# Self-attention pipeline: the fourth score of each step moves behind the product with the values

**Trace summary.** The page is one execution under the profiler, slowest core; times in us unless marked ns, Lnnn a source line. Parts: engine busy times, 40 slices in busy tenths (PEclk is TensorE's granted clock), DMA queues, the critical chain, the costliest instruction groups (busy, mean ns, idle before and its releaser), DMA issues.

```text
span 1454.6 us, 20011 instructions
## 1 busy us (share of the span) xinstructions
PE 1331.9 (92%) x6891; PEld 774.2 (53%) x6891; DVE 946.3 (65%) x1541; ACT 782.0 (54%) x1019; POOL 783.4 (54%) x421
## 2 busy tenths in 40 slices
PE   8999988888888888899999878999999999999996
PEld 6776533333333333336777554444443578888885
DVE  7665667777778878743645557788886295444343
ACT  4221356666766666665666545667776533232331
POOL 4332357777677667663665247555667967501011
PEclk9999799999999999999999998999999999999999
DMA  7464212222222232114555386589774347010100
GB/s 279 173 219 158 81 48 67 81 74 81 85 70 73 68 103 64 41 45 166 197 187 192 105 253 189 159 223 260 213 224 153 124 155 273 1 58 1 58 30 29
DMA packets 95276, 184.07 MB, mean 127 GB/s; under 512 B 15300, under 2 KB 17732, under 8 KB 94664
## 3 DMA queue, kind: packets, MB, share of 16 engines
q1 hardware_dynamic: 95176, 182.77, 39.5%
HBM read 113.24 MB, written 68.42 MB: 125 GB/s over the span
## 4 chain that ended last, share of the span: by engine, by line
PE 37%; issue 30%; DVE 13%; POOL 11%; ACT 5%; DMA 3%; SPq 0%; POOLq 0%; DVEq 0%; ACTq 0%
PE self_ps_o L1810 8%; PE self_ps_s L1762 6%; DVE self_neg_max L2231 6%; PE self_ps_t L91 6%; POOL cross_partial L846 5%; PE self_ps_s L91 4%; PE self_ps_t L1785 3%; PE self_ps_t L1795 2%; PE self_ps_t L1799 2%; ACT self_probs L1977 2%; PE self_ps_o L91 1%; POOL cross_out L853 1%; PE self_ps_t L1887 1%; POOL f_down_lo L905 1%; DMA scratch_cv<-m_v 1%
## 5 line engine op out<-in xcount | busy, mean ns | idle before, releaser
L2231 DVE TENSOR_REDUCE self_neg_max<-self_ps_s 128x1 f32<-128x512 f32 x512 | 323.0, 683 | 113.7 <-PE self_ps_s L1762 113.7
L1977 ACT ACTIVATE self_probs<-self_ps_t 128x1024 f32<-128x1024 f32 x256 | 248.6, 1021 | 111.1 <-PE self_ps_t L1785 108.1
L2104 POOL TENSOR_TENSOR self_partial<-self_probs 128x1024 f32<-128x1024 f32 x64 | 156.8, 2469 | 156.7 <-ACT self_probs L1977 156.7
L1762 PE MATMUL self_ps_s<-self_k_stack,self_q_stack 48*128 48x512 f32 x512 | 175.3, 443 | 39.8 <-DVE self_neg_max L2231 33.4
L935 DVE TENSOR_REDUCE cross_minima<-self_ps_s 128x32 f32<-128x512 f32 x256 | 162.5, 682 | 28.9 <-PE self_ps_s L522 23.8
L1810 PE MATMUL self_ps_o<-self_probs,self_v 128*32 128x512 f32 x1024 | 139.8, 618 | 22.9 <-DVE self_first L2247 11.9
L2104 POOL TENSOR_TENSOR self_partial<-self_partial,self_probs 128x1024 f32<-128x1024 f32 x64 | 156.9, 2471 | 4.1 <-ACT self_probs L1977 2.9
L707 ACT ACTIVATE cross_probs<-self_ps_t 128x1024 f32<-128x1024 f32 x128 | 125.6, 1020 | 49.9 <-PE self_ps_t L545 48.3
L1762 PEld LDWEIGHTS self_ps_s<-self_k_stack,self_q_stack 48*128 48x128 f32 x512 | 76.7, 191 | 126.2 <-DVE self_neg_max L2231 115.7
L91 PE MATMUL self_ps_t<-f_y_hi,f_up_hi 128*128 128x512 f32 x352 | 137.4, 390 | 0.5 <-DVE f_y_lo L1001 0.5
L91 PE MATMUL self_ps_t<-f_y_lo,f_up_hi 128*128 128x512 f32 x352 | 137.0, 389 | 0.0
(11 more groups left out here) (300 smaller groups left out, 2723.2 us busy)
## 6 DMA issues: line engine op xcount, KB each, us to landing
self_q_stack<-scratch_q SPq DMA_DIRECT2D x192, 64.0 KB, 2.2
self_k_stack<-scratch_k SPq DMA_DIRECT2D x192, 64.0 KB, 2.2
cross_q_stack<-scratch_cq SPq DMA_DIRECT2D x48, 256.0 KB, 4.8
cross_k_stack<-scratch_ck SPq DMA_DIRECT2D x48, 256.0 KB, 6.8
scratch_q<-parts SPq DMA_DIRECT2D x8, 1024.0 KB, 4.0
scratch_k<-parts SPq DMA_DIRECT2D x8, 1024.0 KB, 4.0
scratch_ck<-m_parts SPq DMA_DIRECT2D x16, 512.0 KB, 3.5
scratch_cq<-m_parts SPq DMA_DIRECT2D x16, 512.0 KB, 3.2
```

Source lines behind the costliest of these rows:

```text
L1762: pe.matmul(bank[:, :], q_stack[rows, h % SLOTS, pair, n * P:(n + 1) * P], k_stack[rows, h % SLOTS, pair, :], start=True, stop=True).then_ ...
L1977: act.activation(probs[:, st % PB, 2 * pair:2 * pair + 2, :], slot[:, :, :], ACT.Exp, scale=SCALE).then_inc(turn_read, 1)
L2104: pool.tensor_tensor(total, former if c == 1 else total, probs[:, st % PB, heads, :], ALU.add).then_inc(added, 1)
L2231: dve.tensor_reduce(neg_max[:, h % 2, col:col + 1], bank[:, :], AX_X, ALU.max, negate=True).then_inc(scores_read, 1)
```

**Old kernel.**

- time, median of 3 runs: 1458.81 us (1454.9 to 1459.77)
- the profiled execution, its own time: 1456.49 us
- its span, granted clock: 1454.6 us, 0.974
- PE busy: 1331.9 us, 92%
- DVE busy: 946.3 us, 65%
- ACT busy: 782.0 us, 54%
- POOL busy: 783.4 us, 54%
- L2231 DVE, reads of the scores: 512 of 683 ns; idle before them, on PE's scores, 113.7 us
- L1762 PE, the scores: 512 of 443 ns; idle before them 39.8 us, 33.4 of it on DVE's reads
- L1810 PE, the products: 1024 of 618 ns; idle before them 22.9 us

**Task.**

```python
q = rope((x @ Wq.T).reshape(b, t, 2 * H, HD)); k = rope(...); v = (x @ Wv.T).reshape(b, t, H, 2 * HD)
...
p1 = softmax(einsum('bthd,bshd->bhts', q1, k1) * scale);  o1 = einsum('bhts,bshd->bthd', p1, v)
p2 = softmax(einsum('bthd,bshd->bhts', q2, k2) * scale);  o2 = einsum('bhts,bshd->bthd', p2, v)
attn = o1 - lam * o2
rms = rsqrt(mean(attn * attn, axis=-1, keepdims=True) + EPS)
attn = attn * rms * gamma * (1.0 - LAMBDA_INIT)
return attn.reshape(b, t, H * 2 * HD) @ Wo.T
```

**Patch.** In each step TensorE now issues the first two uses behind the first shifted pair, as before, but only the third one behind the second pair; the fourth (and the fifth, where there is one) comes behind the product with the values. VectorE's program is unchanged: it reads the first two, forms the quotient where one is due, reads the rest, and then combines or finishes.

```diff
@@ pe, the loop over the steps
                     for pair in range(2):
                         if st < STEPS:
                             shifted(st, pair)
-                        for key in uses[st][2 * pair:2 * pair + 2]:
+                        for key in uses[st][2 * pair:2 + pair]:
                             run(key)
                     if st in rms_of:
                         g = rms_of[st]
...
                             sums(key[1])
                         else:
                             product(*key[1:])
-                    for key in uses[st][4:]:
+                    for key in uses[st][3:]:
                         run(key)
```

**Estimate beforehand.** The prediction took TensorE and VectorE to bound each other in turn in the self-attention. Its terms, -15, +9, +23 and +4 us, summed to +21 us, giving 1480 us, with a range of 1461 to 1498 us.

**After the run.** Run time went up by 7.8%.

The changed kernel takes 1574.98 us (median of 4 runs, 1565.21 to 1579.06) against 1459.29 us (4 runs, 1454.9 to 1464.85): 1.078 times as long, 95% interval 1.074 to 1.082. The profiled execution spans 1563.0 us, and the mean granted clock of TensorE is 0.899, where it was 0.974.

The account below looks back on a forecast made before the run.

Parts of the forecast that it names:

- the late combine of two halves on VectorE: VectorE, behind the late fourth read: the 0.87 us combine is pushed ahead of the next reads, perhaps 0.3 us in 14 groups, +4 us.
- The finish: VectorE, behind the late fourth read: holds up two reads, the quotient and the product, 1.4 to 1.9 us in 14 groups, +23 us.
- The gain of a plain step: Self-attention: a plain step gives about 0.25 us of VectorE's 0.47 us idle time, some 60 steps, -15 us.
- The steps in which TensorE also forms the sums: Self-attention steps c = 1: put at zero, neither gain nor loss.
- The fourth score adding itself behind the quotient: 30 steps whose product waits for the quotient: the fourth score comes behind it, about 0.3 us each, +9 us.
- The rival: From the experiments, not the prediction: TensorE's new order brings the cost by itself, wherever combine and finish stand; no chance given.

**Why the prediction was wrong.**

The change put each step's fourth score behind the product with the values. It was forecast to make the kernel slower, 1480 us with a range of 1461 to 1498 us; it takes 1574.98 us instead of 1459.29 us. The side was right, the size was not, and the step that failed is that the whole sum was made of waits at full speed: TensorE's clock had no term in it. A second step failed too: the late combine of two halves on VectorE was put at 0.3 us and cost over 1 us each time.

**The main cause is TensorE's clock.** From 200 to 550 us of the span the mean granted clock was 0.99 before and 0.78 after. The changed kernel's TensorE stands still longer in one piece ahead of the product that needs VectorE's quotient: 1.39 us, and mostly 2.05 or 2.51 us where VectorE's last instruction on the output (the finish) came in between, against 0.79 us before. In the step behind the combine it now also stands still for 0.93 us ahead of a score. Between 200 and 740 us the clock fell to 1.2 GHz 24 times, each time during such a wait or within 2 us of its end: 12 times at 2.05 to 2.70 us, 4 times at 1.39 us, 8 times at 0.93 us. In 16 of the 24 it stayed there for more than 10 us, and there a plain step, one with neither quotient, combine nor finish, takes 4.16 us instead of 2.71 us. With copies of a score, whose result is never read, put into the wait ahead of that product, the changed kernel took 1499.05 us: more work, 76 us less time, and two groups of steps at full clock as long as without the copies (32.61 and 32.60 us). The Trainium skill, "TensorE: Matmul & The Clock Gate", section "What's actually happening", says that the throttled state is the default and activity releases it. That run agrees: with work in the wait the granted clock from 200 to 550 us was 0.97 instead of 0.78.

**What the clock and the waits are each worth.** An estimate from the two traces: a mean granted clock of 0.899 over 1563.0 us, with two levels of which the lower is one half, means 2 x 0.101 x 1563.0 = 316 us at 1.2 GHz; before it was 2 x 0.026 x 1454.6 = 76 us. The 240 us more, at the 35% that a plain step loses there (1.45 of 4.16 us), make 84 us. The waits at full clock add 2.12 us to two groups of steps, 14 times, 30 us. Together that is 114 us; the two traces are 108 us apart, the medians 116 us. The 35% are those of a plain step alone, so that the sum comes so near is in part luck. By the waits alone the kernel would have come to about 1489 us, inside the forecast range.

**The gain of a plain step** was put at about 0.25 us, because its third score must wait for the late read of the fourth one before. Right: at 2.4 GHz a plain step went from 2.94 to 2.71 us. But it was counted in 60 steps, and in 14 of them the combine of the step before was in the way.

**The steps in which TensorE also forms the sums, at zero.** Nearly: 5.05 became 4.90 us.

**The fourth score adding itself behind the quotient, 0.3 us in 30 steps.** Right in size: with no finish ahead of it, this step went from 3.78 us to 4.13 us, also where finish and combine were moved ahead of the last read.

**The finish, 1.4 to 1.9 us in 14 groups.** Right in place, too large in size. Behind a finish the step grew from 3.78 to 5.27 us, or to 4.79 us where the finish took 0.74 us; 0.35 us of that is the fourth score's, which the forecast counted by itself. That leaves 0.66 to 1.14 us. What was missed is that such a standstill also costs TensorE its clock. With combine and finish moved ahead of the last read, the changed kernel took 1495.73 us, 79 us less.

**The combine, 0.3 us.** Too small: the step behind it grew from 4.01 to 5.27 us, 1.26 us, where the same step without a combine became 0.24 us shorter. VectorE enters the step with the combine still to do, so the reads that free TensorE's score banks come late. And the forecast took its length, 0.87 us, from the trace before; behind the late read it took 1.90 us (median of 16). Why it takes longer there is not shown. With the combine ahead of the last read the step took about 4.0 us again.

**The rival, that the new order of TensorE is harmful by itself,** falls. That order in the plain steps alone cost 23 us (1481.31 us), and with combine and finish early it cost 37 us. But three pairs of the copies in the wait brought these kernels to 1457.74 and 1453.79 us, level with or 0.4% under the kernel before. What the new order costs, it costs through the clock.

**The step that had a clue.** The profile before shows two short falls of the clock in the self-attention, each right behind a wait of 0.79 us, ahead of products that took 1.92 and 1.84 us instead of 1.06 us:

```profile
345.24 1.92 PE L1810 MATMUL self_ps_o<-self_probs,self_v 128*32 128x512 f32 x8 [0.79 <-DVE self_first L2247]
...
529.47 1.84 PE L1810 MATMUL self_ps_o<-self_probs,self_v 128*32 128x512 f32 x8 [0.79 <-DVE self_first L2247]
```

Two such falls in 30 groups could be passed over as a price; they were a warning that longer waits might bring more.

**What stays open:** which waits are followed by a fall. The length of the wait alone does not decide it: in the changed kernel 8 of the 10 waits of 0.93 us that began at full clock were followed by a fall, but only 4 of the 14 waits of 1.39 us, and the wait of 2.51 us ahead of the product at 376.62 us by none. The order in the plain steps alone left the 0.79 us waits as they were, and the clock fell more often all the same. The runs show that work in the wait mostly prevents a fall, not what decides it.

**What to carry to other kernels.**

A kernel whose TensorE runs at full clock between short waits can be near the point where the clock falls: before a change, look at each slice's granted clock and at the longest wait in one piece, and price a longer wait with the clock behind it too. In moving work on one engine, look at what stands behind its consumer on the next engine: here two short VectorE instructions stood behind the moved score's read. Do not take for granted that an instruction keeps its length when it moves: the combine went from 0.87 to 1.90 us. Where a wait can't be taken away, matrix products in it whose result is never read are worth a run.

**What the runs showed that was not expected.**

- Copies of a score, never read, in the wait of every fourth step took 76 us off the changed kernel, 42 us off the one with combine and finish early (1495.73 to 1453.79 us) and 24 us off the one with the plain steps changed (1481.31 to 1457.74 us).
- Making single steps shorter can bring the clock down: with the order changed only in the plain steps the mean granted clock was 0.947, with 0.974 before, and the kernel was 23 us slower.
- The Trainium skill, "TensorE: Matmul & The Clock Gate", section "A second HAM failure mode: psum-queue depth-cycling", tells of a kernel whose TensorE idles briefly between groups of products and whose clock goes back and forth between its two levels. This case agrees: the waits ahead of its 24 falls were 0.93 to 2.70 us, and its granted clock went between 1.00 and 0.50 through most of the stage.
